# One store per tile, separate key and query loads, and a new order of the work beside attention

## The diff under test

The high and low parts of a tile lie side by side and go out in one store (with one for the shift rows, two, where there were five). The heads are reordered in the weights, so that rope, the norms and the loads run over other strides. Key loads and query loads are apart: the first four tiles of batch 0 are loaded together, later tiles bring keys only, and queries come by halves. In every step the product with V is issued ahead of the step's other work. Tiles beside units 8 to 15 start six steps apart from step 65, with their gate product and output projection moved within the tile.

```diff
-LOADS = 12
-STORES = 5 * 16
+KEYS = 4 * 16
+QUERIES = 8 * 16
+STORES = 2 * 16
+EARLY = 5
...
-            qk = bank[:, 0:2 * D].rearrange("p (h r d) -> p h r d", r=2, d=half)
-            sin_part = qk_sin[:, s, :].rearrange("p (h r d) -> p h r d", r=2, d=half)
+            qk = bank[:, 0:2 * D].rearrange("p (q r d h) -> p q r d h", q=2, r=2, d=half)
+            sin_part = qk_sin[:, s, :].rearrange("p (q r d h) -> p q r d h", q=2, r=2, d=half)
 
             def table(k, n):
-                return rope_sb[:, bass.ds(t * 16 + k * half, n)].unsqueeze(1).to_broadcast([P, 2 * H, n])
-
-            v.tensor_tensor(sin_part[:, :, 0, :], qk[:, :, 1, :], table(3, half), ALU.mult).then_inc(d_chain, 1)
-            v.tensor_tensor(sin_part[:, :, 1, :], qk[:, :, 0, :], table(2, half), ALU.mult).then_inc(d_chain, 1)
-            v.tensor_tensor(qk_cos[:, s, :].rearrange("p (h d) -> p h d", d=DH),
-                            bank[:, 0:2 * D].rearrange("p (h d) -> p h d", d=DH), table(0, DH),
+                return rope_sb[:, bass.ds(t * 16 + k * half, n)].unsqueeze(1).unsqueeze(3).to_broadcast([P, 2, n, H])
+
+            v.tensor_tensor(sin_part[:, :, 0], qk[:, :, 1], table(3, half), ALU.mult).then_inc(d_chain, 1)
+            v.tensor_tensor(sin_part[:, :, 1], qk[:, :, 0], table(2, half), ALU.mult).then_inc(d_chain, 1)
+            v.tensor_tensor(qk_cos[:, s, :].rearrange("p (q d h) -> p q d h", q=2, d=DH),
+                            bank[:, 0:2 * D].rearrange("p (q d h) -> p q d h", q=2, d=DH), table(0, DH),
                             ALU.mult).then_inc(d_chain, 1)
...
             v.wait_ge(qkT_ready, 2 * f + 2)
-            v.tensor_scalar(partsT[:, r, 0, :, :].bitcast(U32), qkT[:, r, :, :].bitcast(U32), HIGH_BITS, None,
+            v.tensor_scalar(partsT[:, r, :, 0, :].bitcast(U32), qkT[:, r, :, :].bitcast(U32), HIGH_BITS, None,
                             ALU.bitwise_and).then_inc(high_ready, 1)
 
...
-            v.tensor_reduce(norms[:, bass.ds(i, 1), :].rearrange("p a h -> p (a h)"),
-                            qk_sin[:, s, :].rearrange("p (h d) -> p h d", d=DH), AX.X, ALU.add).then_inc(norms_ready, 1)
+            v.tensor_reduce(norms[:, i, :].rearrange("p (q h) -> p q h", q=2),
+                            qk_sin[:, s, :].rearrange("p (q d h) -> p q h d", q=2, d=DH), AX.X,
+                            ALU.add).then_inc(norms_ready, 1)
 
...
-            for qk in range(2):
-                for k in range(2):
-                    dst = parts_dram[b, qk * H * PR:(qk + 1) * H * PR, cols]
-                    dst = dst.rearrange("(h k d) n -> k h d n", k=2, d=DH)[k]
-                    sp.dma_start(dst, partsT[:, r, k, qk, :]).then_inc(parts_stored[r], 16)
+            sp.dma_start(parts_dram[b, :, cols].rearrange("(c p) n -> p c n", p=P),
+                         partsT[:, r].rearrange("p q k n -> p (q k) n")).then_inc(parts_stored[r], 16)
             sp.dma_start(shift_dram[0, b * H:(b + 1) * H, cols], shiftT[:, r, :]).then_inc(parts_stored[r], 16)
 
         def operands(a, jp, row, count, heads_of, cols):
 
             return a[64 * jp + row:64 * jp + row + count, heads_of, cols].bitcast(F32)
 
-        def load_operands(sp, b, heads_of, cols, sem):
-
-
-            def rows(qk, jp, r0, count):
-                view = parts_dram[b, qk * H * PR:(qk + 1) * H * PR, cols]
-                return view.rearrange("(g j r) n -> j r g n", j=2, r=PR)[jp, r0:r0 + count, heads_of]
-
+        def rows(b, qk, jp, r0, count, heads_of, cols):
+
+            view = parts_dram[b, qk * H * PR:(qk + 1) * H * PR, cols]
+            return view.rearrange("(r j g) n -> j r g n", j=2, r=PR)[jp, r0:r0 + count, heads_of]
+
+        def load_keys(sp, b, heads_of, cols, sem):
             for jp in range(2):
                 for copy in range(2):
-                    sp.dma_start(operands(Kop, jp, copy * PR, PR, heads_of, cols), rows(1, jp, 0, PR)).then_inc(sem, 16)
-                sp.dma_start(operands(Qop, jp, 0, PR, heads_of, cols), rows(0, jp, 0, PR)).then_inc(sem, 16)
-                sp.dma_start(operands(Qop, jp, PR, DH, heads_of, cols), rows(0, jp, DH, DH)).then_inc(sem, 16)
-                sp.dma_start(operands(Qop, jp, PR + DH, DH, heads_of, cols), rows(0, jp, 0, DH)).then_inc(sem, 16)
-            load_shift(sp, b, heads_of, cols, sem)
+                    sp.dma_start(operands(Kop, jp, copy * PR, PR, heads_of, cols),
+                                 rows(b, 1, jp, 0, PR, heads_of, cols)).then_inc(sem, 16)
+
+        def load_queries(sp, b, cols, sem):
+
+
+            heads_of = slice(0, GJ)
+            for jp in range(2):
+                sp.dma_start(operands(Qop, jp, 0, PR, heads_of, cols),
+                             rows(b, 0, jp, 0, PR, heads_of, cols)).then_inc(sem, 16)
+                sp.dma_start(operands(Qop, jp, PR, DH, heads_of, cols),
+                             rows(b, 0, jp, DH, DH, heads_of, cols)).then_inc(sem, 16)
+                sp.dma_start(operands(Qop, jp, PR + DH, DH, heads_of, cols),
+                             rows(b, 0, jp, 0, DH, heads_of, cols)).then_inc(sem, 16)
+            load_shift(sp, b, cols, sem)
...
-        START = {17: 65, 18: 71, 19: 77, 20: 83, 21: 89, 22: 96, 23: 102, 24: 108, 25: 114, 26: 119, 27: 124}
-        OUTPUT = MIXED - 2
+        START = {FIRST + UNITS + k: UNITS * NT + 1 + 6 * k for k in range(LAST - F2)}
+
+        TURN_LATE = {UNITS + 2: 19, UNITS + 5: 23}
...
+        def late_outputs(p):
+
+            i = p - (MIXED - 1)
+            return [i] if 3 <= i < 3 * QT else []
+
+        def turn_step(u):
+
+            return 3 if u in TURN_LATE else 2
 
 
...
-            for t in range(NT):
+            def stored(i):
+                sp.wait_ge(parts_stored[i % RING], STORES * (i // RING + 1))
+
+            everyone, half = slice(0, GJ), [slice(0, QC), slice(QC, L)]
+            for t in range(QT):
                 d_store(sp, 0, t, t)
-                sp.wait_ge(parts_stored[t % RING], STORES * (t // RING + 1))
-                load_operands(sp, 0, slice(0, GJ), slice(t * P, (t + 1) * P), tile_loaded[t])
+            for t in range(QT):
+                stored(t)
+            load_keys(sp, 0, everyone, half[0], first_loaded[0])
+            load_queries(sp, 0, half[0], first_loaded[0])
+            for t in range(QT, NT):
+                d_store(sp, 0, t, t)
+                stored(t)
+                load_keys(sp, 0, everyone, slice(t * P, (t + 1) * P), keys_loaded[t - QT])
+            load_queries(sp, 0, half[1], second_loaded[0])
 
...
-            for t in range(5):
+            def used(units):
+
+                sp.wait_ge(scores_ready, units * 2 * NT)
+
+            def keys(first, last, of, to, loaded):
+                load_keys(sp, 1, slice(2 * first, 2 * last), slice(of * P, to * P), loaded)
+
+            for t in range(QT):
                 store(t)
             for t in range(QT):
-                stored(t)
-            for g in range(3):
-                load(g, 0, QT)
+                stored(NT + t)
+            used(QT)
+            load_queries(sp, 1, half[0], first_loaded[1])
+            store(QT)
+            stored(NT + QT)
+            for g in range(NG - 1):
+                used(NG + g + 1)
+                keys(g, g + 1, 0, EARLY, group_keys[g])
                 if g < 2:
-                    store(5 + g)
-            for t in range(QT, NT - 1):
-                stored(t)
-            for g in range(3):
-                load(g, QT, NT - 1)
-            load(3, 0, QT)
+                    store(EARLY + g)
+            stored(NT + EARLY)
+            stored(NT + EARLY + 1)
+            keys(0, NG - 1, EARLY, NT - 1, late_keys)
             store(NT - 1)
-            stored(NT - 1)
-            load_operands(sp, 1, slice(0, GJ), slice((NT - 1) * P, L), last_loaded)
-            load(3, QT, NT - 1)
+            stored(B * NT - 1)
+            used(UNITS)
+            keys(0, NG, NT - 1, NT, last_keys)
+            keys(NG - 1, NG, 0, NT - 1, group_keys[NG - 1])
+            load_queries(sp, 1, half[1], second_loaded[1])
...
-                if n == 2:
+                if n == 2 and u not in TURN_LATE:
                     copy_o(u - 1, (u - 1) % 2)
+                if n == 2 * turn_step(u) + 1:
+                    divide(u - 1)
                 for p in at_phase(e, 1):
                     b_copy(v, p - 1, (p - 1) % 2, b0)
-                for p in at_phase(e, 3):
+                    a_copy(v, p, p % 2, b0[:, 3 * P:4 * P])
+                for p in at_phase(e, 5):
                     residual(p - 1 - F2, b1)
-                    a_copy(v, p, p % 2, b0)
+                    for i in late_outputs(p):
+                        output(i, b1[:, P:2 * P])
                 for p in at_phase(e, 7):
-                    b_products(v, p, p % 2, b0, b1)
                     if p < LAST:
+                        between = [lambda w=w: copy_o(w - 1, (w - 1) % 2) for w, q in TURN_LATE.items() if q == p]
```

(197 more changed lines are left out.)

6 lines of the change are left out of this document (1 added, 5 removed).

## The program it belongs to

```python
def _ffn(x):
    gate = fp4_linear(x, w_gate)          # 128 -> 352
    y = fp4_linear(x, w_up)
    return fp4_linear(silu(gate) * y, w_down)

def _attn(x):                             # rope on q and k, 16 heads of 8
    scores = einsum('blhd,bshd->bhls', q, k) / sqrt(8)
    out = einsum('bhls,bshd->blhd', softmax(scores), v)
    return out.reshape(B, L, 128) @ W_o.T

x = x + 0.5 * _ffn(_layernorm(x))
x = x + _attn(_layernorm(x))
x = x + 0.5 * _ffn(_layernorm(x))
```

## Baseline

| | us |
|---|---|
| three runs | 494.66, 495.81, 500.11 |
| median | 495.81 |
| profiled execution, its own time | 491.54 |
| profiled execution, span | 489.4 |
| PE busy | 396.5 (81%) |
| DVE busy | 292.0 (60%) |
| ACT busy | 282.1 (58%) |
| L964 ACT exponentials, 256 of 1026 ns | 247.0 |

### One profiled run, no edit

One profiled execution on the slowest core, in us unless ns is written; L12 is line 12 of the kernel. 1 busy time (PEld: TensorE's weight loads), 2 busy tenths in 40 slices (PEclk: granted clock), 3 DMA queues, 4 the chain that ended last, 5 costly groups with the idle time before them and its releaser, 6 DMA issues.

```text
span 489.4 us, 6784 instructions
## 1 busy us (share of the span) xinstructions
PE 396.5 (81%) x2205; PEld 159.9 (33%) x2205; DVE 292.0 (60%) x1015; ACT 282.1 (58%) x388; POOL 73.1 (15%) x170
## 2 busy tenths in 40 slices
PE   0367567678399999999999978989999999986663
PEld 0234233332132333333333323333333333332342
DVE  4899999744226466465474651653556545554695
ACT  1122221145178788888887864867888888673111
POOL 4012333131020211212211200000110000000200
PEclk9976876658589999999999995999999999898776
DMA  6000033323200000002103331000000010000000
GB/s 184 5 1 0 13 83 102 88 79 102 71 23 0 23 17 7 24 8 60 41 28 87 89 100 39 0 1 0 1 2 0 2 43 7 7 5 0 5 7 16
DMA packets 26732, 16.79 MB, mean 34 GB/s; under 512 B 3828, under 2 KB 25204, under 8 KB 26692
## 3 DMA queue, kind: packets, MB, share of 16 engines
q1 hardware_dynamic: 26119, 15.96, 11.7%
q10 hardware_dynamic: 576, 0.39, 0.3%
HBM read 10.76 MB, written 5.57 MB: 33 GB/s over the span
## 4 chain that ended last, share of the span: by engine, by line
PE 51%; DVE 19%; SPq 13%; ACT 7%; issue 4%; DMA 4%; POOL 1%; DVEq 0%; ACTq 0%; POOLq 0%
PE ps L1102 18%; PE ps L1084 13%; ACT prob L964 7%; PE ps L342 4%; SPq L470 4%; PE ps L299 4%; SPq L454 3%; PE ps L296 3%; PE ps L331 2%; PE ps L377 2%; DMA shift_dram<-shiftT 2%; SPq L471 2%; PE ps L1110 2%; DVE bscale L229 2%; SPq L472 1%
## 5 line engine op out<-in xcount | busy, mean ns | idle before, releaser
L964 ACT ACTIVATE prob<-ps 128x1024 f32<-128x1024 f32 x256 | 247.0, 1026 | 86.2 <-PE ps L1084 85.3
L1102 PE MATMUL ps<-prob,Vop 128*32 128x512 f32 x1024 | 144.2, 637 | 0.0
L1084 PE MATMUL ps<-Qop,Kop 34*128 34x512 f32 x512 | 105.9, 475 | 22.8 <-DMA Qop<-shift_dram 14.4
L1084 PEld LDWEIGHTS ps<-Qop,Kop 34*128 34x128 f32 x512 | 43.1, 193 | 145.8 <-ACT prob L964 109.2
L282 POOL TENSOR_TENSOR rstd<-moments,eps 128x1 f32<-128x1 f32 x48 | 9.1, 189 | 206.1 <-DVE moments L514 141.2
L342 PE MATMUL ps<-wdT,hT 128*128 128x128 f32 (+1 forms) x192 | 34.9, 326 | 4.9 <-ACT hT L213 4.9
L348 DVE SCALAR_TENSOR_TENSOR X<-ps,X 128x128 f32<-128x128 f32 x32 | 9.3, 290 | 45.2 <-PE ps L342 44.9
L296 PE MATMUL ps<-wguT,xT 128*128 128x352 f32 x64 | 31.7, 582 | 3.9 <-ACT xT L213 3.8
L310 DVE SCALAR_TENSOR_TENSOR th<-th,ps 128x352 f32<-128x352 f32 x32 | 16.5, 517 | 30.3 <-ACT th L303 30.3
L342 PEld LDWEIGHTS ps<-wdT,hT 128*128 128x128 f32 (+1 forms) x192 | 28.4, 222 | 17.3 <-ACT hT L213 9.2
L1102 PEld LDWEIGHTS ps<-prob,Vop 128*32 128x32 f32 x1024 | 20.5, 110 | 40.6 <-issue 31.6
(11 more groups left out here) (93 smaller groups left out, 464.2 us busy)
## 6 DMA issues: line engine op xcount, KB each, us to landing
parts_dram<-partsT SPq DMA_DIRECT2D x64, 64.0 KB, 2.0
Kop<-parts_dram SPq DMA_DIRECT2D x52, 64.0 KB
Qop<-parts_dram SPq DMA_DIRECT2D x26, 64.0 KB
Qop<-parts_dram SPq DMA_DIRECT2D x52, 32.0 KB
X<-x SPq DMA_DIRECT2D x2, 512.0 KB, 6.1
Kop<-parts_dram SPq DMA_DIRECT2D x16, 48.0 KB
out<-X SPq DMA_DIRECT2D x1, 512.0 KB, 2.6
out<-X SPq DMA_DIRECT2D x8, 64.0 KB, 1.6
```

Of the source, the lines that this page charges most:

```text
L964: a.activation(prob[:, step % SLOTS, 2 * pr:2 * pr + 2, :], ps[pr][:, :, :], ACT.Exp, scale=SM_SCALE).then_inc(probs_ready, 1)
L1084: last = pe.matmul(ps[pr][:, q, :], Kop[r0:r0 + KS, gj, st * P:(st + 1) * P], Qop[r0:r0 + KS, gj, half * QC:(half + 1) * QC], start=True, ...
L1102: last = pe.matmul(ps[2][32 * j:32 * j + 32, u % 2, :], Vop[u % 2][:, st, j, :], prob[:, step % SLOTS, j, :], start=(st == 0), stop=(st == ...
```

## Timing with the edit

The changed kernel takes 473.23 us (median of four runs, 470.75 to 475.3). The kernel before, run beside it, takes 497.96 us (494.66 to 501.36).

A forecast was written before the change was run, and what follows sets the result against it. The prediction took SyncE's issuing of transfers to bound the first attention unit, with TensorE nearly full in the rest of the second batch. Terms 14.5 + 4.6 + 3 + 4 + 3 = 29 us off 495.8 gave 467 us, range 458 to 478.

The forecast's parts named there:

- The first unit wins 14.5 us: First attention unit, bound by SyncE issuing transfers: 36.5 us falls to 22 us, 14.5 us gained, all on the path.
- the step on the issues: First unit: two stores per tile and four key loads for each later tile put a tile at 4.5 us.
- the step on the keys being there: First unit: with a tile at 4.5 us, the keys are there before each step wants them.
- its way to slower: Ahead of attention: new strides slow VectorE and the large joint load arrives late, giving 502 us; slower by over 1% 0.02.
- The stall for the last tile, 4.6 us, and 3 us of the cold clock behind it go: TensorE's wait for the second batch's last tile goes with four issues, not twelve: 4.6 us, plus 3 us of cold clock.
- 4 us from fewer stalls in the rest of the second batch: Rest of second batch: product with V ahead and even six steps give VectorE's quantisation its time; a guess of 4 us.
- 3 us at the end: Kernel end: last product with V, at 448.74 behind the last quantised tile's transpose, now goes first: 3 us.

## Looking back

### Why the prediction was right, and where it was wrong

The change was forecast at 467 us, 458 to 478, and 473.23 us was measured, 24.7 us below before where the sum had 29. The direction and the range held. The largest term of the sum was wrong in its mechanism, and two of the others were off in size.

That the number came out inside the range is in part luck. By the traces the 14.5 us of the first unit did not come at all (1.5 us were lost), and the other terms brought 18.4 us where the sum had 14.6. A further 8.3 us lie between the medians that no trace places. With the 16.4 us of the traces alone, 495.8 would have become 479.4 us, outside the range.

**The main cause of the gain**, as far as the traces place it, is that TensorE no longer stalls in the second batch (attention units 8 to 15), and that its clock no longer drops behind those stalls: it reads 1.00 in each of these units that is shown, where it read 0.89 to 0.92 in four of five. The two traces differ by 16.4 us; five of these eight units got 16.8 us shorter together. Two separate parts of the change do it. The new stores and loads take away the 4.6 us wait for the last tile in unit 8; the unit fell from 25.5 to 18.8 us. The new order of work takes away the waits for VectorE in later units; alone, with the old transfers, the kernel took 484.4 us against 495.3. The new transfers alone, with the old order, took 483.4.

**"The first unit wins 14.5 us": wrong.** The prediction counted SyncE's issues (5 stores and 12 loads per tile, now 2 and 4) and took it that keys would be there when wanted. It left out that the first four tiles' keys and queries, now one load, can begin only once the fourth tile is stored, and that 2 MB take their time: issued from 89.0 us, they landed at 113.4, with the DMA engines full until 105 us and about half busy behind it, 100 GB/s in the mean. The first exponential came 12.0 us later, the unit was 10.5 us shorter, and the next one began 1.5 us later than before. In the five traces with the joint load (the changed kernel and four variants) the second unit began at 134.0 to 139.0 us, in the two with the old transfers at 137.5 and 138.3; the joint load took away what the fewer issues gave. With the first four tiles loaded one by one and all else as changed, attention started at 102.0 us, as before the change, its first unit took 23.1 us (forecast 22), and the kernel took 461.9 us, not 473.2. So the step on the issues was right, and the step on the keys being there was wrong. The joint load costs 6.7 us by the ratios to before and 7.7 against an equally fast kernel on the same chip; the 11.3 us between the medians hold the difference of two chips too. The prediction named a late joint load, but only as its way to slower, where it belonged to the likeliest case.

The Trainium skill, in "SBUF — State Buffer", section "Door 1: The DMA port swizzle", has the rate of a DMA follow from the partitions that it reaches, and gives 104 GB/s for the 16 partitions from 0 on, at 1 MiB. These loads write 16 or 8 partitions each, and the 117 to 119 GB/s that the trace shows while the DMA engines are full are near it, though that figure is for one transfer and here ten large ones stood in one queue. No run here changed the partitions, so the ports as the reason stay untested; that the joint load ends 20 us behind its last issue is measured.

**"The stall for the last tile, 4.6 us, and 3 us of the cold clock behind it go": right.** Unit 8 won 6.7 us and unit 9 2.2 us, 8.9 for 7.6 forecast. With the new transfers alone both units were already as short (18.9 and 19.8 us). With the new order alone unit 8 kept its length (26.6 us), while unit 9 came to 19.7. Which part of the new transfers ends the wait, the fewer issues or their order, was not tried apart.

**"4 us from fewer stalls in the rest of the second batch": right kind, too small, and one reason wrong.** Units 10, 14 and 15 won 7.9 us. The prediction gave the product with V, moved ahead of a step's other work, a share. It has none that shows: with the product put back last the kernel took 469.6 us, and its units 9 and 10 were 19.8 and 18.8 us, as in the changed kernel. What counts is how VectorE's pieces lie. With the old starts of the tiles (two gaps of only five steps) TensorE waited for two quantisations again, units 13 to 15 were 4.9 us longer, and the kernel took 476.4 us. With the two late output copies put back behind a whole quantisation it waited 1.8 us twice, those two units were 6.7 us longer, and the kernel took 477.4 us. Both are slower than the changed kernel by more than 5 us by the ratios to before, but the intervals overlap a little; the waits in the traces are the firmer evidence. The order inside a tile was not tried alone. The 4 us were a guess, near the 3.8 us that TensorE waited in these units before the change (1.8 once, 1.0 twice). The units won twice that, as a lower clock had followed the waits: 0.92 in the mean of units 10 and 14. With the late copies put back, one of the two 1.8 us waits made its unit 1.7 us longer and the other 5.0, as the clock read 0.50 for five microseconds behind it. A product with V then takes 1.87 us for 0.99.

The Trainium skill, in "TensorE: Matmul & The Clock Gate", section "HAM oscillation — how this bites in real kernels", describes a kernel whose waits for transfers send TensorE back to its lower clock, so that the work behind each wait starts cold and each wait costs more than its own length. The waits there are longer than these. The traces here agree in kind where the clock read 0.50 behind a wait of 1.8 or 1.0 us, and show that an equal wait can also pass without it.

**"3 us at the end", as the last product with V goes first: half.** Behind the last exponential 45.1 us became 43.5. The last product with V no longer waits for the last tile's transpose, but that tile now starts a step later.

**Not predicted:** unit 7 got 0.8 us longer with the product with V ahead (20.5 us, and 19.7 with it behind). The rope and norms on other strides changed nothing that shows: VectorE is busy 293.1 us, before 292.0.

Two things stay open. The medians differ by 24.7 us and the two traces by 16.4; the timed runs of before took longer than its profiled one, and no trace shows where. The runs of before also scatter in clock (0.86 to 0.91 in the mean of an execution). And alone, the two parts give 10.9 and 11.9 us, 22.8 together (9.1 and 12.0 by the ratios); the rest to 24.7 is within what the runs scatter.

### What to carry to other kernels

Joining loads saves issues, but a joint load starts at its last producer: reckon its bytes at the rate that the trace shows for such transfers, and add that behind the last store, before counting the issues saved. A store that is issued behind such a load lands late with it (19.3 us here), and so does whatever waits for that store. Where the consumer needs everything at once, keep the first loads spread under the work ahead, and join only those that have time. A short wait of TensorE in a dense stretch is to be priced with the granted clock behind it, and a helper engine's urgent copy belongs inside its long chain, not behind it.

### What the runs showed of the hardware that was not expected

- The busy share of the DMA engines does not follow from what they move. In the kernel before, 78 GB/s in unit 0 showed a share of 0.29; the joint load showed 1.05 at 119 GB/s.
- Two waits of TensorE of the same length, 1.8 us, in the same run had different ends: clock 1.00 behind one, 0.50 for five microseconds behind the other. TensorE's work just ahead of both was the same. A shorter wait, 1.0 us, was followed by 0.50 with the new transfers alone, and waits of 1.2 and 1.7 us were not with the old starts of the tiles. In these runs the length of a wait alone does not tell whether the clock falls.
- The same first unit took 21.0 us at a mean clock of 0.87 and 24.9 us at 0.69, in two kernels whose first units and transfers are alike (the new transfers alone, and the changed kernel with the product with V last). So two executions of the same work at the start can differ by some 4 us, and the granted clock is the difference that shows.
